# Context in 32-row tiles with a PSUM bank each, and the output projection behind three projection units

## The diff under test

The scores and the context now share one PSUM tensor of four banks, `sv_ps`. The context of a head is four matmuls of 32 rows of v, one for each sequence, and each sequence writes a bank of its own; probT has no zeros any more, and one VectorE transpose fills it where four did. TensorE's order in a tile becomes scores, three projection units, output projection of the tile before, context, (next x transposes,) three projection units, transposes of y; it was scores, four units, output projection, two units, context, transposes of y. The last two tiles take the scores in turn, too. Waits and the order of copies on VectorE and ScalarE follow.

```diff
@@ -112,12 +112,14 @@
         v = [sb(f"v{u}", [P, SGT, HD]) for u in range(2)]
         prob = sb("prob", [P, NH, L])
         prob4 = prob[:].rearrange("p (r n) j -> p r n j", r=2)
-        probT = sb("probT", [P, NH, P])
+        probT = sb("probT", [P, NH, L])
         rowmax = sb("rowmax", [P, NH])
         rowsum = sb("rowsum", [P, NH])
         rowinv = sb("rowinv", [P, NH])
         vecT_hi = sb("vecT_hi", [P, HC, P], F32R)
         vecT_lo = sb("vecT_lo", [P, HC, P], F32R)
+        vecT_hi_b = vecT_hi[:].rearrange("p c (b i) -> p b c i", b=GB)
+        vecT_lo_b = vecT_lo[:].rearrange("p c (b i) -> p b c i", b=GB)
         x_res = [sb(f"x_res{g}", [P, D]) for g in range(SGT)]
         res = sb("res", [P, D])
         y_nat = sb("y_nat", [P, D])
@@ -151,9 +153,10 @@
         xT_ps = ps("xT_ps", [P, KT, TOK])
         proj_ps = [ps(f"proj_ps{u}", [P, 512]) for u in range(2)]
-        score_ps = ps("score_ps", [P, 2, 512])
-        s_view = score_ps[:, :, 0:NH // 2 * L].rearrange("p r (n j) -> p r n j", j=L)
-        vecT_ps = ps("vecT_ps", [P, HC, P])
+        sv_ps = ps("sv_ps", [P, GB, 512])
+        s_view = sv_ps[:, 0:2, 0:NH // 2 * L].rearrange("p r (n j) -> p r n j", j=L)
+        vec_view = sv_ps[:, :, 0:HC * L].rearrange("p b (c i) -> p b c i", i=L)
         oy_ps = ps("oy_ps", [P, 2, D])
         o_ps = oy_ps[:, 0, :]
         yT_ps = oy_ps[:, 1, :].rearrange("p (k t) -> p k t", k=KT)
@@ -226,7 +229,8 @@
             def _(pe):
                 def xtr(u, turn):
+                    if turn * 2 + u:
+                        pe.wait_ge(xlo_done, turn * 2 + u)
                     pe.wait_ge(x_in[u], turn * (16 * NX) + 16 * NX)
                     for k in range(KT):
                         for g in range(SGT):
@@ -263,11 +267,12 @@
                     ins.then_inc(proj_done, 1)
                 def scores(T, u, g):
-                    if g:
-                        pe.wait_ge(s_ident, 1)
-                        if above_zero(T):
-                            pe.wait_ge(sub_done, T)
+                    if above_zero(T):
+                        pe.wait_ge(vlo_done, T)
+                    if g == 0:
+                        pe.wait_ge(evac_act, (T // SGT + 1) * (NPROJ // 2))
+                        pe.wait_ge(evac_dve, (T // SGT + 1) * (NPROJ // 2))
                     for n in range(NH):
                         r = (n % 2) * DH
                         for b in range(GB):
@@ -279,12 +284,13 @@
                 def context(T, u, g):
                     pe.wait_ge(probT_done, T + 1)
-                    if above_zero(T):
-                        pe.wait_ge(vlo_done, T)
+                    pe.wait_ge(sub_done, T + 1)
                     for n in range(NH):
                         r = (n % 2) * DH
-                        ins = pe.matmul(vecT_ps[r:r + DH, n // 2, :], v[u][:, g, n * DH:(n + 1) * DH], probT[:, n % 2 * (NH // 2) + n // 2, :],
-                                        start=True, stop=True)
+                        for b in range(GB):
+                            rows = slice(b * L, (b + 1) * L)
+                            ins = pe.matmul(vec_view[r:r + DH, b, n // 2, :], v[u][rows, g, n * DH:(n + 1) * DH],
+                                            probT[rows, n % 2 * (NH // 2) + n // 2, :], start=True, stop=True)
                     ins.then_inc(pv_done, 1)
                 def project_out(T):
@@ -315,28 +321,20 @@
                     nxt = s + 1
                     for g in range(SGT):
                         T = s * SGT + g
-                        if ahead or g == 0:
-                            scores(T, u, g)
+                        scores(T, u, g)
                         if ahead:
-                            for j in range(6 * g, 6 * g + 4):
+                            for j in range(6 * g, 6 * g + 3):
                                 proj(nxt, j)
                         if above_zero(T):
                             project_out(T - 1)
+                        context(T, u, g)
+                        if ahead == 2 and g == SGT - 1:
+                            xtr(u, pair + 1)
                         if ahead:
-                            for j in range(6 * g + 4, 6 * g + 6):
+                            for j in range(6 * g + 3, 6 * g + 6):
                                 proj(nxt, j)
-                        elif g == 0:
-                            scores(T + 1, u, 1)
-                        context(T, u, g)
                         if above_zero(T):
                             ytr(T - 1)
-                    if ahead:
-                        pe.wait_ge(evac_act, (s + 2) * (NPROJ // 2))
-                        pe.wait_ge(evac_dve, (s + 2) * (NPROJ // 2))
-                        pe.wait_ge(sub_done, s * SGT + SGT)
-                    if ahead == 2:
-                        xtr(u, pair + 1)
                 pe.wait_ge(s_ident, 1)
                 xtr(0, 0)
@@ -344,8 +342,6 @@
                     pe.wait_ge(w_lo_done, j // 2 + 1 if j < 9 else 6)
                     proj(0, j)
-                pe.wait_ge(evac_act, NPROJ // 2)
-                pe.wait_ge(evac_dve, NPROJ // 2)
                 xtr(1, 0)
                 steps(pe, step)
                 project_out(2 * NSG - 1)
@@ -391,12 +387,13 @@
                         if ahead:
                             evac(s + 1, 1 - u, 6 * g)
                             evac(s + 1, 1 - u, 6 * g + 2)
-                            evac(s + 1, 1 - u, 6 * g + 4)
                         act.wait_ge(pv_done, T + 1)
                         if above_zero(T):
                             act.wait_ge(o_done, T)
-                        act.activation(vecT_hi[:], vecT_ps[:], ACT.Copy).then_inc(vhi_done, 1)
+                        act.activation(vecT_hi_b, vec_view, ACT.Copy).then_inc(vhi_done, 1)
+                        if ahead:
+                            evac(s + 1, 1 - u, 6 * g + 4)
                         if above_zero(T):
                             yT_copy(T - 1)
                     if ahead == 2:
@@ -455,29 +452,26 @@
                         dve.wait_ge(max_done, T + 1)
                         dve.tensor_tensor(prob4, s_view, rowmax[:].rearrange("p (r n) -> p r n", r=2).unsqueeze(3)
                                           .broadcast_to([P, 2, NH // 2, L]), ALU.subtract).then_inc(sub_done, 1)
-                        if ahead:
-                            evac(s + 1, 1 - u, 6 * g + 1)
                         dve.wait_ge(exp_done, T + 1)
                         dve.tensor_reduce(rowsum[:], prob[:], AX.X, ALU.add).then_inc(sum_done, 1)
                         dve.wait_ge(sum_done, T + 1)
                         dve.reciprocal(rowinv[:], rowsum[:]).then_inc(inv_done, 1)
                         if ahead:
-                            evac(s + 1, 1 - u, 6 * g + 3)
+                            evac(s + 1, 1 - u, 6 * g + 1)
                         dve.wait_ge(prob_done, T + 1)
                         if above_zero(T):
                             dve.wait_ge(pv_done, T)
-                        for b in range(GB):
-                            ins = dve.transpose(probT[b * L:(b + 1) * L, :, b * L:(b + 1) * L],
-                                                prob[b * L:(b + 1) * L, :, :])
-                        ins.then_inc(probT_done, 1)
+                        dve.transpose(probT[:].rearrange("p n i -> p (n i)"), prob[:].rearrange("p n j -> p (n j)"))\
+                            .then_inc(probT_done, 1)
                         if above_zero(T):
                             norm(s - (1 - g), T - 1, 1 - g)
+                        dve.wait_ge(vhi_done, T + 1)
+                        dve.tensor_tensor(vecT_lo_b, vec_view, f(vecT_hi_b), ALU.subtract).then_inc(vlo_done, 1)
+                        if above_zero(T):
                             norm_out(T - 1)
                         if ahead:
+                            evac(s + 1, 1 - u, 6 * g + 3)
                             evac(s + 1, 1 - u, 6 * g + 5)
-                        dve.wait_ge(vhi_done, T + 1)
-                        dve.tensor_tensor(vecT_lo[:], vecT_ps[:], f(vecT_hi[:]), ALU.subtract).then_inc(vlo_done, 1)
                     if ahead == 2:
                         xlo(s + 2)
@@ -485,7 +479,6 @@
                     dve.wait_ge(w_hi_done, n + 1)
                     dve.tensor_tensor(chunk(n)[3], chunk(n)[1], f(chunk(n)[2]), ALU.subtract).then_inc(w_lo_done, 1)
-                dve.memset(probT[:], 0.0)
                 weights_lo(0)
                 xlo(0)
                 weights_lo(1)
```

## What the kernel has to compute

```python
L, B, _ = h.shape                      # 32, 256
q = (h @ Wq).reshape(L, B, N_HEAD, D_HEAD)
k, v = jnp.split(h @ Wkv, 2, axis=-1)
...
score = jnp.einsum('ibnd,jbnd->ijbn', q, k) * scale
prob = jax.nn.softmax(score, axis=1)
vec = jnp.einsum('ijbn,jbnd->ibnd', prob, v).reshape(L, B, N_HEAD * D_HEAD)
return vec @ Wo
...
x = _layernorm(x + _L0_attn_ref(x, L0_attn_Wq, L0_attn_Wkv, L0_attn_Wo), axis=-1)
```

## Where the time went without the edit

| | before |
|---|---|
| median of 3 runs | 1523.52 us (1520.9 to 1525.6) |
| the profiled execution | 1523.9 us, span 1522.1 us |
| PE (TensorE matmul) busy | 1392.8 us, 92% |
| DVE (VectorE) busy | 1018.5 us, 67% |
| ACT (ScalarE) busy | 536.2 us, 35% |
| POOL (GpSimd) busy | 352.4 us, 23% |
| a VectorE copy of a projection unit, L428 | 692 ns |
| a ScalarE copy of a projection unit, L373 | 598 ns |
| TENSOR_SCALAR of the layer norm, L448, from 400 to 592 us | 414 ns |

### Profiler output for the unedited kernel

The page is one execution under the profiler, slowest core; times in us unless marked ns, Lnnn a source line. Parts: engine busy times, 40 slices in busy tenths (PEclk is TensorE's granted clock), DMA queues, the critical chain, the costliest instruction groups (busy, mean ns, idle before and its releaser), DMA issues. The chain is left out here.

```text
span 1522.1 us, 44480 instructions
## 1 busy us (share of the span) xinstructions
PE 1392.8 (92%) x18896; PEld 1295.8 (85%) x18896; DVE 1018.5 (67%) x2555; ACT 536.2 (35%) x1230; POOL 352.4 (23%) x359
## 2 busy tenths in 40 slices
PE   7999999999999999999999999995898888888985
PEld 7888898888998888988888888884788888888884
DVE  5666666666665666666666666664488888888884
ACT  4222222222222222222222222211566666666661
POOL 0001010010100100101001010010245655556654
PEclk9999999999999999999999999996799999999996
DMA  4000000000000000010000100002011111111110
GB/s 139 13 20 17 19 16 21 21 16 20 16 19 23 16 19 16 17 26 16 20 16 16 25 17 19 16 13 74 21 40 46 45 50 49 42 49 49 49 38 28
DMA packets 51582, 45.27 MB, mean 30 GB/s; under 512 B 11540, under 2 KB 49848, under 8 KB 51384
## 3 DMA queue, kind: packets, MB, share of 16 engines
q1 hardware_dynamic: 51112, 41.89, 9.6%
q10 hardware_dynamic: 272, 0.52, 0.1%
HBM read 25.60 MB, written 8.39 MB: 22 GB/s over the span
## 5 line engine op out<-in xcount | busy, mean ns | idle before, releaser
L252 PE MATMUL proj_ps<-xT_hi,w_hi 128*128 128x256 f32 x1024 | 296.2, 289 | 29.7 <-issue 26.0
L252 PE MATMUL proj_ps<-xT_lo,w_hi 128*128 128x256 f32 x1024 | 290.4, 284 | 0.0
L252 PE MATMUL proj_ps<-xT_hi,w_lo 128*128 128x256 f32 x1024 | 290.2, 283 | 0.0
L252 PEld LDWEIGHTS proj_ps<-xT_hi,w_hi 128*128 128x128 f32 x1024 | 196.7, 192 | 34.7 <-issue 33.4
L510 POOL TENSOR_TENSOR prob<-prob,rowinv 128x512 f32<-128x512 f32 x64 | 67.2, 1050 | 607.5 <-DVE rowinv L463 607.5
L252 PEld LDWEIGHTS proj_ps<-xT_lo,w_hi 128*128 128x128 f32 x1024 | 196.9, 192 | 0.6 <-issue 0.6
L252 PEld LDWEIGHTS proj_ps<-xT_hi,w_lo 128*128 128x128 f32 x1024 | 197.0, 192 | 0.0
L471 DVE STREAM_TRANSPOSE probT<-prob 32x512 f32<-32x512 f32 x256 | 179.3, 700 | 4.9 <-POOL prob L510 2.3
L480 DVE TENSOR_TENSOR vecT_lo<-vecT_ps,vecT_hi 128x1024 fp32r<-128x1024 f32 x64 | 78.4, 1225 | 129.2 <-ACT vecT_hi L399 129.2
L302 PE MATMUL oy_ps<-wo_hi,vecT_hi 128*128 128x256 f32 x512 | 144.2, 282 | 4.5 <-DVE vecT_lo L480 4.5
L302 PE MATMUL oy_ps<-wo_hi,vecT_lo 128*128 128x256 f32 x512 | 144.1, 281 | 0.0
(11 more groups left out here) (164 smaller groups left out, 3465.4 us busy)
## 6 DMA issues: line engine op xcount, KB each, us to landing
x_nat<-in_x_dram SPq DMA_DIRECT2D x256, 32.0 KB, 1.9
x_res<-in_x_dram SPq DMA_DIRECT2D x256, 32.0 KB, 1.8
c<-yT SPq DMA_DIRECT2D x32, 256.0 KB, 2.8
out_dram<-y SPq DMA_DIRECT2D x64, 128.0 KB, 1.8
q_nat<-in_ctx_dram SPq DMA_DIRECT2D x32, 77.0 KB
yT<-in_L_attn_Wkv_dram SPq DMA_DIRECT2D x4, 512.0 KB, 7.0
yT<-in_L_attn_Wo_dram SPq DMA_DIRECT2D x2, 512.0 KB, 9.9
qT<-in_L_xattn_W_l_dram SPq DMA_DIRECT2D x1, 1024.0 KB, 5.7
```

The costliest lines, as they stand in the source:

```text
L252: ins = pe.matmul(bank[:, h * TOK:(h + 1) * TOK], w[:, j // 4, k, c * P:(c + 1) * P], t[:, k, :], start=(m == 0), stop=(m == 5))
```

## On the chip

Change in run time: +0.56%.

The kernel became slower: 1532.55 us (median of 14 runs, 1525.88 to 1534.95) against 1523.12 us (14 runs, 1520.9 to 1526.06), a ratio of 1.0056 with a 95% interval of 1.0046 to 1.0066. The profiled execution took 1531.6 us with a span of 1529.8 us, 7.7 us more than the span before.

A forecast was written before the change was run, and what follows sets the result against it. TensorE was taken to bound the attention at 32.0 us a step. Saving 1.4 us in the context less 1.0 of waits gives 13 us in 32 steps; about 2 us lost in the last tiles: 1512 us, range 1490 to 1545.

The forecast's parts named there:

- TensorE sets the pace, 32.0 us a step: In the attention, TensorE needs 16.0 us a tile, standing still little more than 1.00 us ahead of a step's first projection.
- The context at the pace of the scores saves 0.68 us a tile, 1.4 us a step: TensorE's context, as 128 small instructions, was to fall from 1.97 us a tile to the scores' 1.29.
- New waits of 2.2 us a step in place of 1.2: TensorE's waits a step: sixth unit 0.9 and 0.4 us, scores 0.5, next projection 0.4; together 2.2 against about 1.2.
- Net 0.4 us a step, 13 us: Attention steps: 1.4 us saved in the context less 1.0 of added waits, over 32 steps.
- The last two tiles give back 2 us: At the attention's end, the last two tiles, whose scores no longer run ahead, were to lose about 2 us.
- The step that failed: Context on TensorE: 128 small instructions in place of 32, at the scores' pace, saving 0.68 us a tile.
- The wait ahead of the scores: At a step's end, the scores were to wait about 0.5 us for the copy of the last projection unit.
- The strongest way to a slower kernel: Row groups don't overlap, context stays at 1.97 us or more, waits add 1.0 us a step: 1555 us; slower 0.27.

## Review

### Why the prediction was wrong

It said 1512 us, 1490 to 1545, faster with a chance of 0.6; the kernel takes 1532.55 us and is slower by 0.56%. The main cause is that TensorE ran out of instructions, which come to it in packets, or blocks, of 256: in 11 of 29 steps it stopped at the end of the step's first scores or right behind them, up to 2.5 us, until a packet had landed, and in seven of them went on at half the clock. That cost 39.6 us, more than the 28 us that shorter steps saved. Moving one wait, the one for the copies of v, from ahead of these scores to the context behind them, with all the rest of the change kept, brought 1498.13 us.

- *TensorE sets the pace, 32.0 us a step.* Right: 31.83 us before, and after the change a step without a stop took 30.87 us, in which the matmuls stood still 0.66 us ahead of the scores and 0.2 us in the projections.
- *The context at the pace of the scores saves 0.68 us a tile, 1.4 us a step.* The mechanism was right, the size was not: the tile's context fell from 1.97 to 1.49 us, not to 1.29. With the old context put back into the new order, steps without a stop took 31.90 us, so the new form is worth 1.03 us a step.
- *New waits of 2.2 us a step in place of 1.2.* Too dear. In each tile the sixth projection unit was to wait for the copy of the fourth, 0.9 us in a step's first tile and 0.4 in its second; weight loads waited there 0.43 us (12.9 us in 30 times) and 0.37 us (11.5 us in 31), of which matmuls felt 0.2 us in the first tile and next to nothing in the second. The wait of the scores for the last copy is 0.66 us where 0.5 was forecast, and the one ahead of the next projection, forecast at 0.4, is gone. With the new order and the old context a step without a stop took 31.90 us against 31.83: 0.07 us for the order, not 1.0.
- *Net 0.4 us a step, 13 us.* Without stops it would have been 0.96 us, 28 us in 29 steps. *The last two tiles give back 2 us:* they took 4.0 us less.
- *The step that failed* is the one that set "128 small instructions" for 32 and priced them by the time of the matmuls alone; how fast instructions arrive was put at nothing, without a reason. Each matmul comes with a weight load, so a tile's context is now 256 instructions, as its scores are, and a step has 1385 in place of 1002. Such a burst passes in 1.3 to 1.5 us, while no two packets of 256 started less than 3.2 us apart in the changed kernel. The stops of 29 steps cost 1.5 us in the kernel before, 14.4 us in the new order with the old context put back, and 39.6 us with the new context. With no-ops that only moved the ends of blocks, the changed kernel took 1513.97 us with the ends at harmless places and 1599.1 us with the ends where it had stopped. In the two profiled executions, 88 us apart, 69 us are the stops and 12 the longer start, where 69 more no-ops stood.
- *The wait ahead of the scores* was in the forecast with its own 0.5 us. Its real price was another: it makes the stops long. In the kernel whose no-ops put block ends where it stops, moving it behind the scores with the block ends unchanged made 1531.94 us of 1599.1, and stops of 2.2 to 2.8 us became 0.5 to 1.2 us. The traces show why: the packet for which TensorE stops started 1.23 us behind the scores' first matmul in the mean, and 0.48 us before it once the wait was moved, and the stops shrank by the same 1.7 us. What makes a packet start is not shown; that TensorE, while it stands at a wait, can't draw its instructions ahead fits these times.
- *The strongest way to a slower kernel* was named as row groups of the new context that don't overlap, with a context of 1.97 us or more. It didn't come: the context took 1.49 us, and the loss came from elsewhere.

The Trainium skill, in "Runtime: NRT & Kernel Launch", section "Instruction fetch mechanics", says that instructions come in blocks of 16 KiB, 256 of them, while the one before is executed, and that crossing a block's end is "mostly hidden". The block agrees with this trace (198 packets of 16 KB); that it is hidden holds for most steps, and not for the eleven that stopped. The measurement decides: in this kernel, where 256 instructions pass in 1.3 us, it is not always hidden.

Open is where the 2.2 us behind the attention come from; the kernels of the experiments take 0.9 to 4.8 us more there than the kernel before.

### What to carry to other kernels

Splitting a matmul into many short ones also buys instructions: count how many pass in a burst, and look in the trace for idle time without a releaser at its end, with an instruction packet landing inside it. Right ahead of a burst, wait only for what the burst itself reads. A stop can cost twice its length, since the clock may fall during it: here one of 2.46 us cost 5.04.

### What the runs showed of the hardware

- A stop at a block's end lasted up to 2.5 us in the changed kernel. In the six stops inside the scores the instruction packet started within 0.2 us of the stop's beginning, took 0.9 to 1.2 us, and the next matmul began 1.2 to 1.6 us after it had landed.
- Where no-ops put a block's end at the bad place in every second step, of two steps with a stop of 2.20 us one kept the clock at 1.00 and took 33.9 us, another lost it and took 36.7: the half clock cost 2.8 us beside the stop. "TensorE: Matmul & The Clock Gate" of the Trainium skill (section "What's actually happening") has two levels of the clock, the lower for an idle engine; the rows at 0.50 behind a stop agree.
- Counting up a semaphore in TensorE's stream isn't free between large matmuls: 23 of them cost 0.55 to 0.66 us a step in the mean, some 24 to 29 ns each. At the start, 69 more delayed the first scores by 11.7 us, for which no run here gives a reason.
